# Finished attention heads turned by a 72-column matmul with the unit matrix instead of 128-column transpositions

### What is the reference?

```python
q, k, v = (shp(q), shp(k), shp(v))            # (B, 16, 1024, 8)
attn = softmax(einsum('bhsd,bhtd->bhst', q, k), axis=-1)
ctx = einsum('bhst,bhtd->bhsd', attn, v)
ctx = ctx.transpose(0, 2, 1, 3).reshape(B, S, D)
```

### What was edited?

The four transpositions of a turn become four ordinary f32 matmuls. Their stationary tile is the same 128x128 piece of `pv_sb`; the moving operand is no longer the whole unit matrix but the 72 columns of it that pick the rows in use, read as eight runs of nine. The results lie side by side in the bank, 288 columns instead of 512, and ScalarE's copy reads one run of 288 instead of 32 runs of nine at a distance of 16.

```diff
+    HEAD_ROWS = 2 * J * (HD + 1)
...
-                nc.scalar.activation(heads_sb[:, :, :, :, :].rearrange("p t j h c -> p (t j h) c"),
-                                     src.rearrange("p (n c) -> p n c", c=16)[:, :, 0:HD + 1],
-                                     ACT.Identity).then_inc(heads_copied, 1)
+                nc.scalar.activation(heads_sb[:, :, :, :, :].rearrange("p t j h c -> p (t j h c)"),
+                                     src[:, 0:ST * HEAD_ROWS], ACT.Identity).then_inc(heads_copied, 1)
...
                 pe.wait_ge(pv_evac, group + 1)
+                used = ident[:, :].rearrange("p (n c) -> p n c", c=16)[:, :, 0:HD + 1]
                 for t in range(ST):
-                    last = nc.tensor.transpose(dst[:, t * 128:(t + 1) * 128], pv_sb[:, t * 128:(t + 1) * 128],
-                                               ident[:, :])
+                    last = nc.tensor.matmul(dst[:, t * HEAD_ROWS:(t + 1) * HEAD_ROWS],
+                                            pv_sb[:, t * 128:(t + 1) * 128], used, start=True, stop=True)
                 last.then_inc(heads_turned, 1)
```

### What does the profiler show before the change?

One profiled execution on the slowest core, in us unless ns is written; L12 is line 12 of the kernel. 1 busy time (PEld: TensorE's weight loads), 2 busy tenths in 40 slices (PEclk: granted clock), 3 DMA queues, 4 the chain that ended last, 5 costly groups with the idle time before them and its releaser, 6 DMA issues.

```text
span 1342.1 us, 31375 instructions
## 1 busy us (share of the span) xinstructions
PE 1281.3 (95%) x12608; PEld 379.4 (28%) x12608; DVE 1243.2 (93%) x1304; ACT 1172.4 (87%) x2223; POOL 244.7 (18%) x371
## 2 busy tenths in 40 slices
PE   2799999999999999999999999999999999999997
PEld 1222222332222322232222232233222232222223
DVE  6899999999999999999999999999999999999980
ACT  3179998989999899899999989898999989999996
POOL 4052004204301003301321100320430100000010
PEclk8599999999999999999999999999999999999999
DMA  6333223333223233223243222333322333222100
GB/s 174 67 84 80 45 53 68 79 61 77 71 52 62 55 63 71 74 53 61 63 86 61 63 56 50 67 81 61 76 71 53 62 56 61 62 61 63 28 4 17
DMA packets 70805, 85.57 MB, mean 64 GB/s; under 512 B 23844, under 2 KB 42148, under 8 KB 70660
## 3 DMA queue, kind: packets, MB, share of 16 engines
q1 hardware_dynamic: 64960, 69.38, 25.0%
q0 software_dynamic: 4016, 12.98, 3.3%
q10 hardware_dynamic: 1684, 1.20, 0.3%
HBM read 66.21 MB, written 14.68 MB: 60 GB/s over the span
## 4 chain that ended last, share of the span: by engine, by line
PE 79%; DVE 15%; issue 3%; DMA 1%; ACT 1%; POOL 1%; SPq 0%; POOLq 0%; ACTq 0%; DVEq 0%
PE psum L863 36%; PE psum L843 22%; PE psum L828 15%; DVE neg_max L1134 13%; PE psum L738 2%; PE psum L872 1%; PE psum L743 1%; PE psum L768 1%; DMA x_all<-in_x 1%; PE psum L788 1%; ACT p_exp L678 1%; DMA max_q<-q_parts 0%; PE psum L774 0%; DVE bn_st L948 0%; DVE ug L1074 0%
## 5 line engine op out<-in xcount | busy, mean ns | idle before, releaser
L1134 DVE TENSOR_REDUCE neg_max<-psum 128x1 f32<-128x1024 f32 x1024 | 1178.2, 1218 | 44.7 <-PE psum L828 40.5
L678 ACT ACTIVATE p_exp<-psum 128x512 f32<-128x512 f32 x2048 | 1097.6, 598 | 101.2 <-PE psum L843 56.4
L863 PE MATMUL psum<-p_exp,v_now 128*32 128x256 f32 (+1 forms) x7936 | 648.1, 398 | 5.8 <-issue 4.0
L828 PE MATMUL psum<-max_k,max_q 48*128 48x512 bf16 x2048 | 409.3, 384 | 25.9 <-DVE neg_max L1134 18.4
L843 PE MATMUL psum<-exp_q,exp_k 50*128 50x512 bf16 x2048 | 420.0, 387 | 3.2 <-ACT p_exp L678 2.8
L863 PEld LDWEIGHTS psum<-p_exp,v_now 128*32 128x32 f32 x7936 | 156.5, 108 | 389.8 <-ACT p_exp L678 337.0
L843 PEld LDWEIGHTS psum<-exp_q,exp_k 50*128 50x128 bf16 x2048 | 111.0, 92 | 438.3 <-ACT p_exp L678 369.8
L828 PEld LDWEIGHTS psum<-max_k,max_q 48*128 48x128 bf16 x2048 | 103.1, 94 | 62.2 <-DVE neg_max L1134 42.2
L521 POOL CAST max_rows<-neg_max 128x16 bf16<-128x16 f32 x64 | 12.7, 199 | 480.4 <-DVE neg_max L1134 480.4
L529 POOL TENSOR_TENSOR ctx_all<-heads_sb,sum_inv 128x128 f32<-128x128 f32 x64 | 25.6, 423 | 225.2 <-DVE sum_inv L1141 225.1
L461 POOL COPY v_now<-v_all 128x256 f32<-128x256 f32 x32 | 12.8, 400 | 273.4 <-PE psum L863 273.4
(11 more groups left out here) (102 smaller groups left out, 352.6 us busy)
## 6 DMA issues: line engine op xcount, KB each, us to landing
max_q<-q_parts SPq DMA_DIRECT2D x62, 192.0 KB
max_q<-q_parts SPq DMA_DIRECT2D x62, 128.0 KB
max_k<-k_parts SPq DMA_DIRECT2D x64, 96.0 KB
exp_q<-q_parts SPq DMA_DIRECT2D x64, 96.0 KB
exp_k<-k_parts SPq DMA_DIRECT2D x64, 96.0 KB
max_k<-k_parts SPq DMA_DIRECT2D x64, 64.0 KB
max_q<-q_parts SPq DMA_DIRECT2D x64, 64.0 KB
exp_q<-q_parts SPq DMA_DIRECT2D x64, 64.0 KB
```

What stands on the lines that cost most here:

```text
L678: nc.scalar.activation(p_exp[:, s % 2, j, :], score_bank("score", J * s + j), ACT.Exp, scale=SCALE).then_inc(exp_done, 1)
L828: mm = nc.tensor.matmul(dst[:, c * HQ:(c + 1) * HQ], max_q[64 * c:64 * c + KR, mg % 2, 2 * p + h, q0:q0 + 128], max_k[64 * c:64 * c + KR, ...
L863: last = nc.tensor.matmul(pv_bank[32 * j:32 * j + 32, cols], v_rows, p_exp[:, q % 2, j, cols], start=opens, stop=(half == 1 and t == T - 1 ...
L1134: nc.vector.tensor_reduce(neg_max[:, mu % 2, col:col + 1], max_slot("max", n), AX.X, ALU.max, negate=True).then_inc(ring_free, 1)
```

### How fast was the old version?

| what | before |
|---|---|
| median time | 1342.07 us |
| time of the profiled execution | 1343.88 us |
| its span in the profile | 1342.1 us |
| TensorE matmul busy | 1281.3 us (95%), 12608 instructions |
| TensorE weight loads busy | 379.4 us (28%) |
| VectorE busy | 1243.2 us (93%) |
| ScalarE busy | 1172.4 us (87%) |
| GpSimd busy | 244.7 us (18%) |
| mean granted TensorE clock | 0.982 |
| turning of heads, line 872 | 21.0 us busy, 128 matmul records |
| copy of turned heads, line 638 | 32 of 417 ns median |

### Faster or slower?

The kernel now needs 1.0% more time.

The changed kernel took 1357.64 us (median of 6 runs, 1357.21 to 1358.95), the kernel before 1342.55 us on the same chip (median of 6). The ratio is 1.0105, with a 95% interval of 1.0093 to 1.0116: slower by 15.1 us. The profiled execution took 1357.21 us, with a span of 1355.4 us and a granted TensorE clock of 0.983, against 1342.1 us and 0.982: the clock is no part of it.

The account below looks back on a forecast made before the run. The prediction took TensorE to bound the kernel where the change acts; a turn going from 0.58 to 0.85 us adds 0.27 us, over 30 turns 8 us, giving 1350 us, with a range of 1342 to 1356 us.

Parts of the forecast that it names:

- the turn lies on the path: TensorE's turning line has 1.3% of the last-ending chain, 17.4 us, 30 of 32 turns, so VectorE's pace hides few.
- the change makes eight passes out of four: In TensorE's turn, four transpositions of 128 columns become eight matmul passes of 72, so no work is halved.
- The length of the new turn: On TensorE a turn was expected to take 0.85 us, adding 0.27 us each, 8 us over 30 turns.
- The upper bound: If eight loads of the 128x128 stationary tile set TensorE's pace, a turn takes up to 0.97 us.
- The copy of one run of 288 elements: ScalarE's copy keeps 288 elements per partition, off the path; reading one run should give nothing the end sees.
- The strongest way to the other side: On TensorE, weight loads hide behind shorter passes: a turn of 0.50 us, 2.4 us saved over 30 turns, 1339.7 us.

### Why was the prediction wrong, though its direction was right?

The main cause of the slowdown: an ordinary f32 matmul leaves two passes over the array where the transposition leaves one, and each pass loads the 128x128 stationary tile again, which keeps the passes 0.111 us apart although their columns are fewer. The turning line went from 128 records to 256 and one turn from 0.585 to 1.042 us; over 32 turns TensorE, which was the bound, was busy 14.5 us longer, of the 15.1 us that the kernel lost (1342.55 to 1357.64). Doing each old transposition twice, eight passes of the old kind, cost nearly as much: 1357.61 us against 1343.27 us, 14.3 us.

**That the turn lies on the path** was right. It was argued from the turn's 1.3% of the chain, 30 of 32 turns; after the change the share was 2.3%, again 30 turns, and in five kernels with a changed turn, what the turning line was busy longer met the added time within 1.1 us.

**That the change makes eight passes out of four** was right, as read from four other f32 matmuls of the same kernel, which showed eight records and eight loads. The trace after shows exactly that.

**The length of the new turn was mis-sized, and this is the step that failed.** The prediction set two bounds, 0.61 us if a pass shrank with its columns and 0.97 us if the loads set the pace, and took 0.85 us between them, a loss of 8 us and 1350 us; the kernel lies above its range of 1342 to 1356 us. The turn measured 1.04 us: 0.19 us more than 0.85, or 6.1 of the 7.6 us between the forecast and the measured time. There was nothing to take a middle of. With the 128-column tile the moving columns hardly count: matmuls with all 128 columns took 1.088 us a turn, with 72 they took 1.042 and, with 54 of these left out, 0.997 us. The columns of the stationary tile do: with 64 instead of 128, which leaves out half of each result, a turn of as many passes took 0.646 us and the kernel 1344.97 us against 1343.27 us.

**The upper bound was itself too low.** The span of eight loads, 0.97 us, was taken for the whole turn. But TensorE is not done when the last load is: the next products started 0.12 us after the end of the last load at 128 columns, 0.08 us at 72 and 0.03 us at 18, with the same span of loads. The prediction had this in hand: four f32 matmuls of 128 columns on another line of the kernel before (743) held TensorE 1.09 us, with the same span of loads, and 0.51 us more over 30 turns would have been 1357.4 us. What the fewer columns save is the columns of one pass, behind the last load. From 128 columns to 18 a turn lost 0.091 us, 0.83 ns a column. The products with values agree: two passes over four tiles side by side (their records start within 0.02 us) take 1.00 us at 512 columns and 0.57 us at 256, which is (1.00 - 0.57) / 2 / 256 = 0.84 ns a column for one pass. So of eight passes one is seen. That the other seven stream while the next load runs is argued from this; the records of the matmuls show only that from the second on they start 0.11 us apart at 128, 72 and 18 columns alike.

The Trainium skill, in "TensorE: Matmul & The Clock Gate", section "LDWEIGHTS (loading the stationary operand)", gives the time of a weight load in ns as about the columns of the stationary tile divided by 1.2, whatever the contraction; worked out by it, an estimate, that is 107 ns for 128 columns and 53 for 64. For ordinary f32 matmuls the traces agree: the second load of a turn started 108 ns after the first with 128 columns and 55 ns after it with 64. For f32 transpositions they do not, and the measurement decides: with 128 columns too, the second load started 57 ns after the first. No run here varies the contraction.

**The copy of one run of 288 elements** was expected to give nothing that the end sees. It took 411 ns after 417 ns. The old copy, behind matmuls with all 128 columns, took 411 ns as well, so the layout did not make that difference, and the kernel was no faster with it (1359.10 us).

**The strongest way to the other side**, loads that hide behind shorter passes at 0.50 us a turn, did not occur. The eight loads spanned 0.97 us with 72 columns as with 128, so shorter passes brought them no nearer together.

### What carries over to other kernels?

To price a small f32 matmul on a path, count its records and the columns of its stationary tile before its moving columns: with a 128-column tile a pass cost 0.12 to 0.14 us here, whether it moved 18 columns or 128. Where a transposition is replaced by a matmul with a part of the unit matrix, the fewer columns must first pay for a second pass and a second load. If another line of the same kernel already has the new form, its length is the price; up to the 128 columns tried here, only one pass of it may be scaled by the columns.

### What did the runs show of the hardware that was not expected?

The two operations differ little in what a pass costs and mainly in how many there are: eight transpositions of 128 columns took 1.02 us and eight f32 matmul passes of 128 columns 1.09 us. Their loads do differ: for the same 128x128 tile, the second load of a turn starts 0.057 us after the first in a transposition and 0.108 us after it in a matmul.

Cutting the moving columns from 128 to 18, to a seventh, shortened a turn of eight passes by 8% (1.088 to 0.997 us), while halving the stationary tile shortened it by 38% (1.042 to 0.646 us).

One reading fits all these turns, as an estimate: passes follow each other at the longer of two times, the load (0.108 us, or 0.055 us for 64 columns, or 0.057 us in a transposition) and the columns at 0.83 ns each. By it the matmuls over the 128-column tile wait for their loads, 0.111 us apart as measured; the transpositions of 128 columns (0.109 us apart) and the 72 columns over the 64-column tile (0.062 us apart) wait for their columns, 0.106 and 0.060 us. Then the twice-made transpositions came out close to the changed kernel because two different limits happen to lie close together. No run varies the columns of a transposition, so this stays an argument.
